# A diffusion layer: old terms held in place in PSUM, side and source terms merged by GpSimd, convolutions begun a unit earlier

**Profiler page.** One profiled execution on the slowest core, in us unless ns is written; L12 is line 12 of the kernel. 1 busy time (PEld: TensorE's weight loads), 2 busy tenths in 40 slices (PEclk: granted clock), 3 DMA queues, 4 the chain that ended last, 5 costly groups with the idle time before them and its releaser, 6 DMA issues. The chain is left out here.

```text
span 26729.1 us, 210573 instructions
## 1 busy us (share of the span) xinstructions
PE 23698.6 (89%) x62228; PEld 10828.6 (41%) x62228; DVE 22926.2 (86%) x19937; ACT 13469.1 (50%) x26394; POOL 16813.9 (63%) x9347
## 2 busy tenths in 40 slices
PE   4999999999999999999999998888888888888888
PEld 2444444444444444444444444333333333333333
DVE  7998999899989998989999988788788878887888
ACT  3666666666666666666666665333233323332332
POOL 3777777777777777777777776444444444444444
PEclk9999999999999999999999999999999999999999
DMA  3222222222222222222222222000000000000000
GB/s 141 80 79 78 79 80 78 79 81 80 78 79 80 79 79 79 80 79 79 79 80 79 78 79 74 22 25 22 24 23 25 25 22 22 25 25 22 22 25 24
DMA packets 475004, 1597.76 MB, mean 60 GB/s; under 512 B 37904, under 2 KB 237968, under 8 KB 338688
## 3 DMA queue, kind: packets, MB, share of 16 engines
q1 hardware_dynamic: 473856, 1584.29, 16.7%
HBM read 1445.74 MB, written 138.41 MB: 59 GB/s over the span
## 5 line engine op out<-in xcount | busy, mean ns | idle before, releaser
L518 POOL TENSOR_TENSOR hc<-hh,c_wide 128x1024 f32<-128x1024 f32 x4096 | 9642.2, 2358 | 3957.8 <-DVE hh L768 3956.3
L768 DVE TENSOR_TENSOR_SCAN hh<-dA_ps,hh 128x1024 f32<-128x1024 f32 x4096 | 9350.2, 2283 | 275.1 <-ACT dA_ps L563 275.1
L853 PE MATMUL y_ps<-hc,ident 128*128 128x512 f32 x16384 | 7883.8, 604 | 0.0
L563 ACT ACTIVATE dA_ps<-delta,decay 128x511 f32<-128x511 f32 x8192 | 5316.3, 681 | 1801.9 <-DVE hh L768 1797.2
L759 DVE TENSOR_TENSOR hh<-du,B_ps 128x1022 f32<-128x1022 f32 x4096 | 4928.8, 1203 | 741.6 <-PE B_ps L843 637.1
L853 PEld LDWEIGHTS y_ps<-hc,ident 128*128 128x128 f32 x16384 | 3167.6, 194 | 2991.4 <-issue 2687.5
L1473 POOL TENSOR_TENSOR q_old<-q_old,src 128x1024 f32<-128x1024 f32 x384 | 1020.9, 2659 | 2565.9 <-DVE q_old L1543 2565.9
L1680 PE MATMUL work_a<-sn,taps 128*128 128x508 f32 (+2 forms) x4608 | 2081.9, 592 | 157.5 <-ACT ot L1379 157.5
L843 PE MATMUL B_ps<-bc,select 96*128 96x512 bf16 x4096 | 1593.9, 389 | 563.5 <-DVE hh L759 550.4
L1680 PE MATMUL work_b<-sn,taps 128*128 128x508 f32 (+2 forms) x4608 | 2009.9, 589 | 41.0 <-issue 29.8
L886 PE MATMUL G<-xi,conv_of 128*128 128x512 f32 x4096 | 1925.3, 592 | 3.0 <-ACT xs L607 2.3
(11 more groups left out here) (200 smaller groups left out, 36349.7 us busy)
## 6 DMA issues: line engine op xcount, KB each, us to landing
c_wide<-c_dram SPq DMA_DIRECT2D x1024, 1024.0 KB, 4.6
xh<-x_dram SPq DMA_DIRECT2D x240, 384.0 KB, 4.9
stat_x<-in_x SPq DMA_DIRECT2D x32, 2048.0 KB, 7.4
xt<-in_x SPq DMA_DIRECT2D x128, 512.0 KB, 5.7
xr<-in_x SPq DMA_DIRECT2D x128, 512.0 KB, 5.7
x_dram<-x SPq DMA_DIRECT2D x128, 512.0 KB, 6.7
xres<-x_dram SPq DMA_DIRECT2D x128, 512.0 KB, 5.8
out<-ot SPq DMA_DIRECT2D x128, 512.0 KB, 3.5
```

The lines of the kernel that those rows point to most:

```text
L518: tt(hc[:, v % HC], hh[:, v % HH], c_wide[:, v // CG % 2, v % CG].unsqueeze(1).broadcast_to([P, MH, T]), ALU.mult).then_inc(hC_done.sem, 1)
L563: last = nc.scalar.activation(dA_ps[:, v % 2, k, 1:T], delta[:, t % 2, m, 1:T], ACT.Exp, scale=decay[:, m, n:n + 1])
L768: nc.vector.tensor_tensor_scan(states, dA_ps[:, v % 2].rearrange("p k t -> p (k t)"), states, 0.0, ALU.mult, ALU.add).then_inc(scan_done.s ...
L853: last = nc.tensor.matmul(y_ps[:, k], ident[:], hc[:, v % HC, k], start=(n == 0), stop=(n == N - 1))
```

**Starting point.**

| | before |
| --- | --- |
| time, median of 3 | 26727.42 us (26726.87 to 26733.95) |
| the profiled execution | 26730.99 us, its span 26729.1 us |
| layer 0, 2000 to 15000 us, busy of 13000 us | PE 11969.92, DVE 11727.78, ACT 8341.24, POOL 9741.90 |
| diffusion layer, 20000 to 23000 us, busy of 3000 us | PE 2601.09, DVE 2393.89, ACT 906.53, POOL 1380.35 |
| granted TensorE clock there | 0.97 of full speed |

**Task.**

```python
K, DT, LAM2 = (5, 0.2, 4.0)
g  = relu(_bn(_dwconv(h, wg), ...))
g1 = relu(_bn(_dwconv(h, wg1), ...))
gy, gx = _sobel(h)
Dx = 1.0 / (gy * gy / LAM2 + 1.0)
Dy = 1.0 / (gx * gx / LAM2 + 1.0)
ux = 0.5 * (roll(g, 1, axis=2) - roll(g, -1, axis=2))
vy = 0.5 * (roll(g1, 1, axis=3) - roll(g1, -1, axis=3))
Ax, Ay = (g * DT, g1 * DT)
Bx, By = (Dx * DT, Dy * DT)
E = (ux + vy) * DT
D = 1.0 / (1.0 + 2.0 * Bx + 2.0 * By)
cm_x, cp_x = (-Ax + 2.0 * Bx, Ax + 2.0 * Bx)
cm_y, cp_y = (-Ay + 2.0 * By, Ay + 2.0 * By)
c0 = 1.0 - 2.0 * Bx - 2.0 * By
for _ in range(K):
    prev = h
    h = D * (c0 * h0 - 2.0 * E * h + cm_x * roll(h, 1, axis=2) + cp_x * roll(h, -1, axis=2)
             + cm_y * roll(h, 1, axis=3) + cp_y * roll(h, -1, axis=3))
    h = h + D * (2.0 * DT) * fsrc
    h0 = prev
return relu(_bn(h, ...))
```

**Modification.**

- Old terms in place: VectorE multiplies the state of the step before in PSUM itself by `c_old` (`old_product`), and TensorE's channel terms accumulate on it; the tile `q_old` and TensorE's identity matmuls of steps 0 to 4 (10 of a unit) are gone. For steps 0 and 1 ScalarE copies the source into PSUM (`seed`).
- GpSimd adds the source to the own term (`add_source`, steps 2 to 4, where it was added to the old term) and subtracts the left from the right side (`merge_sides`, steps 0 to 3), so that VectorE's `add_up` has two additions in place of three in those four steps.
- `sn` has two buffers. `norm` and `rows` run for the unit after next at the start of a unit, and TensorE does the first half of a unit's first convolution already at the end of the unit two before it; the rest of the convolutions, the swirl and the shift move forward by about a step, the swirl ahead of step 4's channel terms.
- The Sobel differences stand before `add_up` of step 0, the diffusivities in step 1 (were after step 2), `own_factor` before `add_up` of step 4 (was after it).
- SyncE issues the load of the unit after next ahead of the residual's load and of the store.

```diff
-    sn = sb("sn", [P, KC, ROWS + 2, W + 2])
+    sn = sb("sn", [P, 2, KC, ROWS + 2, W + 2])
...
-    q_old = sb("q_old", [P, KC, ROWS, W])
...
+    sides_merged = signal("sides_merged", LAST)
+    seeded = signal("seeded", 2)
     acc_mm = signal("acc_mm", K_STEPS)
-    sums = signal("sums", 2 * K_STEPS)
+    sums = signal("sums", K_STEPS + 1)
...
-            wait(act, flux_mm, u - 1, 2 * KC)
-            wait(act, rows_done, u - 1, 3)
-            put(sn[:, :, :, 1:W + 1].rearrange("p k r w -> p (k r) w"), xh[:].rearrange("p k r w -> p (k r) w"))
-            put(sn[:, :, :, 0], xh[:, :, :, 1])
-            put(sn[:, :, :, W + 1], xh[:, :, :, W - 2]).then_inc(sn_done.sem, 1)
+            wait(act, flux_mm, u - 2, 2 * KC)
+            wait(act, rows_done, u - 2, 3)
+            put(sn[:, par, :, :, 1:W + 1].rearrange("p k r w -> p (k r) w"), xh[:].rearrange("p k r w -> p (k r) w"))
+            put(sn[:, par, :, :, 0], xh[:, :, :, 1])
+            put(sn[:, par, :, :, W + 1], xh[:, :, :, W - 2]).then_inc(sn_done.sem, 1)
             wait(act, src_done, u - 2, 2)
+            wait(act, h0_done, u - 2, 1)
             put(hs[:, par].rearrange("p k r w -> p k (r w)"),
                 xh[:, :, 1:ROWS + 1, :].rearrange("p k r w -> p k (r w)")).then_inc(hs_done.sem, 1)
 
...
+        def seed(u, it):
+
+            wait(act, src_done, u, 1)
+            if it:
+                wait(act, side_products, u, it)
+            else:
+                wait(act, fo_done, u - 1, 1)
+            nc.scalar.copy(flat(state(it + 1)), flat(src2[:])).then_inc(seeded.sem, 1)
 
...
         def period(b, r, u, par, finishes, prepares, ahead, bottom=False, last_load=False):
             if finishes:
                 finish_relu(u - 1)
+            seed(u, 0)
+            if ahead:
+                norm(b, u + 2, par)
+            seed(u, 1)
             if prepares:
                 squares(u + 1)
                 first_reciprocal(u + 1)
                 finish_out(u - 1)
             if prepares:
                 diffusivities(u + 1, 1 - par)
+                flux_w(u + 1)
                 moved_factor(u + 1, 1 - par)
-                flux_w(u + 1)
-                if ahead:
-                    norm(b, u + 2, par)
                 first_state(u + 1, 1 - par)
 
...
+        def first_source(u, par):
 
             wait(pool, dd_done, u, 3)
             wait(pool, hs_done, u, 1)
-            wait(pool, acc_mm, u - 1, 2)
+            wait(pool, seeded, u - 1, 2)
             tt(flat(src2[:]), flat(dd_two[:]), flat(hs[:, par]), ALU.mult).then_inc(src_done.sem, 1)
+
+        def later_source(u, par):
+
+            wait(pool, dd_done, u, 2)
             tt(flat(src[:, par]), flat(dd_src[:]), flat(hs[:, par]), ALU.mult).then_inc(src_done.sem, 1)
 
-        def add_source(u, par, i):
-            wait(pool, old_done, u, i + 1)
+        def add_source(u, par, it):
+
+            wait(pool, near_done, u, it + 1)
             wait(pool, src_done, u, 2)
-            tt(flat(q_old[:]), flat(q_old[:]), flat(src[:, par]), ALU.add).then_inc(old_sourced.sem, 1)
+            own = flat(q_mid[:, OWN])
+            tt(own, own, flat(src[:, par]), ALU.add).then_inc(own_sourced.sem, 1)
+
+        def merge_sides(u, it):
+
+            wait(pool, side_products, u, it + 1)
+            tt(flat(q_right[:]), flat(q_right[:]), flat(q_left[:]), ALU.subtract).then_inc(sides_merged.sem, 1)
...
-            if prepares:
-                rows(u + 1)
+            v, other = u + 1, 1 - par
             if finishes:
                 add_residual(u - 1)
-            add_source(u, par, 0)
-            add_source(u, par, 1)
-            if prepares:
-                channel_factors(u + 1, 1 - par)
-                sources(u + 1, 1 - par)
+            merge_sides(u, 0)
+            if ahead:
+                rows(u + 2, par)
+            merge_sides(u, 1)
             add_source(u, par, 2)
             if prepares:
-                side_factors(u + 1, 1 - par)
+                channel_product(v)
+            merge_sides(u, 2)
+            if prepares:
+                channel_sums(v, other)
+            add_source(u, par, 3)
+            merge_sides(u, 3)
+            if prepares:
+                side_factors(v, other)
+            add_source(u, par, 4)
+            if prepares:
+                first_source(v, other)
+                later_source(v, other)
 
...
+        def old_product(u, par, it):
+
+            h = flat(state(it))
+            if it == OLD_STEPS[0]:
+                wait(dve, dd_done, u, 4)
+            wait(dve, side_products, u, it + 1)
+            tt(h, h, flat(c_old[:, par]), ALU.mult).then_inc(old_done.sem, 1)
 
         def add_up(u, it):
 
             new = flat(state(it + 1))
             wait(dve, acc_mm, u, it + 1)
-            wait(dve, near_done, u, it + 1)
+            if it >= 2:
+                wait(dve, own_sourced, u, it - 1)
             tt(new, new, flat(q_mid[:, OWN]), ALU.add).then_inc(sums.sem, 1)
-            wait(dve, sums, u, 2 * it + 1)
-            wait(dve, side_products, u, it + 1)
-            tt(new, new, flat(q_right[:]), ALU.add).then_inc(sums.sem, 1)
-            wait(dve, sums, u, 2 * it + 2)
-            tt(new, new, flat(q_left[:]), ALU.subtract).then_inc(h_done.sem, 1)
+            wait(dve, sums, u, it + 1)
+            if it < LAST:
+                wait(dve, sides_merged, u, it + 1)
+                tt(new, new, flat(q_right[:]), ALU.add).then_inc(h_done.sem, 1)
+            else:
+                tt(new, new, flat(q_right[:]), ALU.add).then_inc(sums.sem, 1)
+                wait(dve, sums, u, it + 2)
+                tt(new, new, flat(q_left[:]), ALU.subtract).then_inc(h_done.sem, 1)
...
         def period(b, r, u, par, finishes, prepares, ahead, bottom=False, last_load=False):
-            products(u, par, 0)
+            near_products(u, par, 0)
+            far_products(u, par, 0)
+            side_pair(u, par, 0)
+            if prepares:
+                sobel(u + 1)
             add_up(u, 0)
             if prepares:
-                sobel(u + 1)
-            products(u, par, 1)
-            if prepares:
                 denominator(u + 1)
-            add_up(u, 1)
-            products(u, par, 2)
-            add_up(u, 2)
-            if prepares:
-                diffusivities(u + 1)
-            products(u, par, 3)
-            add_up(u, 3)
-            products(u, par, 4)
-            add_up(u, 4)
-            if prepares:
-                own_factor(u + 1, 1 - par)
+            for it in range(1, K_STEPS):
+                near_products(u, par, it)
+                far_products(u, par, it)
+                side_pair(u, par, it)
+                if it in OLD_STEPS:
+                    old_product(u, par, it)
+                if it == 1 and prepares:
+                    diffusivities(u + 1)
+                if it == LAST and prepares:
+                    own_factor(u + 1, 1 - par)
+                add_up(u, it)
 
         batch(dve, prep, period, finish)
 
...
-        def old_terms(u, par, it):
+        def open_sums():
+
+            for s in range(2):
+                for k in range(KC):
+                    last = nc.tensor.matmul(state_ps[:, s, k].rearrange("p r w -> p (r w)"), ident[:],
+                                            taps[:, 0, 0, 0:ROWS].rearrange("p i w -> p (i w)"), start=True, stop=True)
+            last.then_inc(sums_open, 1)
+
+        def channel_terms(u, it):
 
             new = state(it + 1)
-            if it == 0:
-                wait(pe, fo_done, u - 1, 1)
-                wait(pe, src_done, u, 1)
-                add(new, ident[:], src2, True, False)
-            elif it == 1:
-                wait(pe, side_products, u, 1)
-                add(new, ident[:], src2, True, False)
+            if it < 2:
+                wait(pe, seeded, u, it + 1)
             else:
-                wait(pe, side_products, u, it)
-                wait(pe, old_sourced, u, OLD_STEPS.index(it - 1) + 1)
-                add(new, ident[:], q_old, True, False).then_inc(old_used.sem, 1)
...
-        def channel_terms(u, it):
-
-            new = state(it + 1)
+                wait(pe, old_done, u, it - 1)
             wait(pe, near_done, u, it + 1)
-            nc.tensor.matmul(new[:, 0], ident[:], q_mid[:, SAME, 1], start=False, stop=False)
-            nc.tensor.matmul(new[:, 1], neg_one[:], q_mid[:, SAME, 0], start=False, stop=False)
+            nc.tensor.matmul(new[:, 0], ident[:], q_mid[:, SAME, 1], start=False, stop=False, skip_group_check=True)
+            nc.tensor.matmul(new[:, 1], neg_one[:], q_mid[:, SAME, 0], start=False, stop=False, skip_group_check=True)
             wait(pe, far_done, u, it + 1)
-            nc.tensor.matmul(new[:, 0], neg_down[:], q_mid[:, MOVED, 1], start=False, stop=True)
-            nc.tensor.matmul(new[:, 1], up_one[:], q_mid[:, MOVED, 0], start=False, stop=True).then_inc(acc_mm.sem, 1)
...
+            convolve(u, par, 1, 0, 9 * KC, True, False, False)
```

(114 more changed lines are left out.)

2 lines of the change are left out of this document (removed).

**Forecast.** VectorE's chain, with waits for TensorE's channel terms and the swirl, was taken to bound a unit. 57.8 + about 4.2 = 62 us, 15 us less in each of 124 units, 1860 us: 24870 us predicted, 24450 to 25400.

**Outcome.** Faster: a run takes 5.5% less time than it did.

The changed kernel took 25272.41 us (median of 4, 25271.18 to 25273.35), beside 26730.68 us for the kernel before (median of 4): a ratio of 0.9454, 95% interval 0.9438 to 0.9471. It is 1458 us faster; the prediction had 1860 us.

What follows compares the result with a forecast made beforehand.

Steps and rivals of the forecast that it cites:

- the gain from the waits: Diffusion unit: VectorE's waits for TensorE's channel terms and the swirl, 14.2 us of a unit, mostly go.
- that half convolution: TensorE, end of the unit before: half a convolution leaves the steps for time in which TensorE stood waiting; no separate size.
- four additions fewer: VectorE in four steps of a unit: one addition of 1.23 us less each, so its part falls by 4.9 us.
- The forecast unit: Unit of the diffusion layer: 57.8 + about 4.2 = 62 us, a gain of 15 us in each of 124 units.
- 57.8 us for VectorE's own work: VectorE in a diffusion unit: 62.7 us of working or pacing between operations falls by 4.9 us to 57.8 us.
- 4.2 us of new waits: Diffusion unit: about 1.5 us for merged sides, 1.5 us for the sourced own term, 1 to 2 us for TensorE.
- the source behind the side factors: Step 4: VectorE waits about 1.5 us for the sourced own term, behind the side factors in GpSimd's queue.
- The way to the other side: GpSimd's longer queue makes each of five steps wait 4 us: unit 78 us, time about 26850 us; no chance given.

**Why the prediction was right in direction and range, and too high in the gain.**

**The main cause.** The kernel became faster because VectorE waits far less for TensorE in a unit of the diffusion layer. Before, a unit of 76.9 us held 7.1 us of waits for the channel terms and 6.4 us for the swirl, TensorE's matmuls whose sum VectorE's own factor needs; after, 2.8 and none, in 64.9 us: 10.7 of the 12.06 us that a unit gained. In the unit before that starts at 20034.5 us nearly all of them stood at its end, where step 4's terms and the swirl came behind convolutions in TensorE's queue:

```profile
20099.54 1.23 DVE L1550 TENSOR_TENSOR state_ps<-state_ps,q_mid 128x1024 f32<-128x1024 f32 x1 [6.54 <-PE state_ps L1659]
...
20109.73 1.22 DVE L1596 TENSOR_TENSOR c_mid<-dd,work_a 128x1024 f32<-128x1024 f32 x1 [6.43 <-PE work_a L1693]
```

With TensorE's amount and order of work put back, the own factor behind the last sums, and GpSimd's source of step 4 ahead of its side factors, the time was 27206.89 us: no gain is left. Of the 15.6 us that a unit lost, 9.1 us were waits for TensorE; the rest was mostly GpSimd, whose merges came late in that order (5.0 us), so the run shows that the gain needs TensorE's part, and not that TensorE's part alone is worth all of it. The prediction read the gain from the waits, named both, and said that most of them would go; that step was right. The change also moved VectorE's Sobel and diffusivity operations forward, which was put back alone in no run; what that order gives, or lets TensorE do earlier, is open.

**Which part of TensorE's change did it.** Two parts were found. One is the swirl ahead of step 4's terms, with the own factor ahead of the last sums: with both moved behind them, and the shift too (two matmuls that move the channel factor by one channel), the kernel took 25973.76 us, 701 us more. But the shift stood ahead of step 4's terms in the kernel before as well, and 2.4 of the 5.8 us a unit were a wait for ScalarE's copy behind it, so the part is worth some 400 us, an estimate from the other waits. The second is the ten identity matmuls that became a product of VectorE in PSUM: put back as work alone, 25650.76 us, 378 us slower. The convolution begun two units ahead: put back alone, 25280.46 us, no difference. The prediction credited that half convolution with a share; the runs give it none, because TensorE has room for it within the unit. The second buffer of normalised rows stayed in that run, so what it is worth is open.

**The additions given to GpSimd.** The prediction counted 4.9 us a unit for four additions fewer on VectorE, and nothing against them. The additions are gone, but a merge on GpSimd keeps VectorE out of its two-input SBUF operations: the second Sobel operation (line 1627 after the change) goes from 1.23 to 3.11 us and the first product of the diffusivities (line 1639) from 1.22 to 2.24 us, each under a merge, and the denominator (line 1634) from 1.22 to 1.39 us under GpSimd's row sums, 3.1 us a unit in all. With all merges undone the kernel took 25468.59 us, so they are worth 196 us and not the 124 * 4.9 = 608 us. Even there the exclusion didn't end: GpSimd's row sums then ran beside the denominator, which took 2.41 us.

**The term that was missing.** The forecast unit was 62 us, 57.8 us for VectorE's own work and 4.2 us of new waits; it measured 64.87 us. With the merges of steps 0 and 1 cut to 8 of 1024 columns, the first two of these lines fell back to 1.23 and 1.22 us, the unit to 62.14 us and the time to 24919.52 us. So the sum failed by the exclusion, which it left out. That this run then came so near the forecast 24870 us is in part luck: the waits were 3.2 us instead of 4.2, while 0.7 of the 14.2 us of old waits, which the sum let go whole, stand at the starts of images and stayed. With these, 57.8 + 0.7 + 3.2 + 3.1 = 64.8 us.

By the page "SBUF — State Buffer" of the Trainium skill, section "Who interferes with whom", the ports that VectorE and GpSimd share are an exclusive lock: a VectorE instruction with two SBUF inputs contends with a GpSimd instruction that reads SBUF, the order of issue decides which of the two is blocked, and a VectorE instruction with at most one SBUF input, outside its two-port modes, isn't concerned. The trace agrees on all three: line 1639 ends 1.07 us after the merge under which it began, the merge of step 0 is 0.9 us longer behind the first Sobel operation (line 1622), and additions with one operand in PSUM take 1.23 us beside GpSimd.

**The new waits.** Their sum was about right by luck: 3 us for GpSimd and 1 to 2 us for TensorE were expected, 0.4 and 2.8 us were measured. In step 4 the prediction had VectorE wait for the source behind the side factors; in the changed kernel's timeline it waited 0.83 us for TensorE. In step 2 TensorE had stood 4.96 us, and the granted clock then had a mean of 0.69 of full speed over the stretch of the four terms (the two levels are 1.2 and 2.4 GHz), so the terms took 5.4 us instead of the 3.6 of step 3:

```profile
20046.13 1.63 PE L1704 MATMUL state_ps<-q_mid,ident 128*128 128x512 f32 x2 [4.96 <-DVE q_mid L1569]
20047.56 1.91 PE L1705 MATMUL state_ps<-q_mid,neg_one 128*128 128x512 f32 x2
20049.26 1.38 PE L1707 MATMUL state_ps<-q_mid,neg_down 128*128 128x512 f32 x2
20050.48 1.02 PE L1708 MATMUL state_ps<-q_mid,up_one 128*128 128x512 f32 x2
...
20059.02 1.02 PE L1704 MATMUL state_ps<-q_mid,ident 128*128 128x512 f32 x2
```

The columns are start, duration, engine, line and operation; each row is one matmul of two instructions, 1.02 us at full clock and 1.9 us at the lower one. With the half convolution in its own unit the four terms took 3.6 us there, but began later, and VectorE's wait for them was the same, 0.77 us.

**The way to the other side.** The strongest way to a slower kernel was that GpSimd's longer queue makes each step wait 4 us. It didn't happen: 0.4 us a unit. With TensorE's old amount and order put back the merges did come late, and VectorE waited 5.4 us a unit for them, so it was a fair rival whose condition, a late TensorE, wasn't met.

**The sum, with what was measured.** 76.9 - 4.3 (channel terms) - 6.4 (swirl) - 4.9 (additions) + 0.4 (merged sides) + 3.1 (exclusion) = 64.8 us; the unit measured 64.87 us. Over 124 units, 12.06 us make 1495 us; the whole gained 1458 us. By the starts of the own factor's line over the whole layer, about 17 of these 37 us are the stretch counted, since the mean unit there is 76.77 us before and 64.84 us after; 15 us are the three changes of image, at 133.4 us from one own factor to the next instead of a mean of 128.4; the rest lies at the layer's start and end. The starts of images do one more half convolution and one more set of row sums after the change; that these make them longer wasn't tested.

**What to carry to other kernels.**

Before work moves from VectorE to GpSimd, list what VectorE does at that moment: if it is an operation with both inputs in SBUF, the two run one after the other, and the move hides nothing (two merges of 2.36 us cost VectorE 2.9 us here and saved it two additions of 1.23 us). Put such a piece beside operations that read PSUM, or leave it where it was; merges in steps 2 and 3 alone, which meet no such operation, weren't run. Then look where GpSimd's other work falls, since a collision can move: with all merges undone its row sums lengthened the denominator from 1.39 to 2.41 us. And look for this cost in the mean durations of unchanged lines, since it shows as busy time and in no list of waits; for the rest, judge a reordering by the wait that ends last at each step, because parts don't add up (701, 378 and 8 us for parts moved back alone, 1935 us for TensorE's whole amount and order, which made GpSimd late as well).

**What the runs showed of the hardware that I had not expected.**

- VectorE's operations with two SBUF inputs and GpSimd's operations on SBUF shut each other out for whole operations: the fixed work of line 1627 takes 1.23 us alone and 3.15 us when it starts 2.07 us before the end of a GpSimd merge; a merge behind line 1622 takes 3.26 us instead of 2.36. In the run with two merges cut short, a merge of 8 columns took 1.11 us when it began under that same line, 0.21 us otherwise.
- Float32 matmuls accumulated onto values that ScalarE and VectorE had written into PSUM, in every unit, after four matmuls at the start had written the tile once.
